# A fused transformer block in fp32: how value sums are turned for the projection, and how keys get into block diagonals

### Which function is being tuned?

```python
C = 256; H = 16; D = C // H; TOPK = 16; HID = 1024
m = silu(mod) @ w_ada + b_ada        # split into shift, scale and gate for S, C and M
# S, for each sequence (128 rows are one window)
qkv = (_ln(x) * (1 + sc_msa) + sh_msa) @ w_qkv + b_qkv
attn = softmax(q k^T / sqrt(D))      # per head
x = x + (concat_heads(attn @ v) @ w_so + b_so) * g_msa
# C
q = (_ln(x) * (1 + sc_mca) + sh_mca) @ w_q + b_q
k, v = split(context @ w_kv + b_kv)
top_s, top_i = top_k(q k^T / sqrt(D), TOPK)
x = x + (concat_heads(softmax(top_s) @ v[top_i]) @ w_co + b_co) * g_mca
# M
u = (_ln(x) * (1 + sc_mlp) + sh_mlp) @ w_m1 + b_m1
x = x + (silu(u[..., :HID]) * u[..., HID:] @ w_m2 + b_m2) * g_mlp
# L
q = _ada_ln(x) @ Wq + bq
k, v = split(_ada_ln(ctx) @ Wkv + bkv)
x = x + concat_heads(softmax(q k^T / sqrt(D)) @ v) @ Wp + bp
```

### What does the change do?

The value sums are no longer turned on TensorE. VectorE transposes the 128x512 result of "sum" straight out of PSUM in blocks of 32x32 and takes the reciprocal of the denominators ("flip"), GpSimd multiplies ("divide"), and VectorE transposes the 128x256 quotients in blocks into the layout of the projection ("flop"). For the blocks to land in the order of the channels, a strip now holds other pairs of head and half, so the order of heads within `quad`, the rows of the output weights and the value biases are as in the reference. The keys are written by ScalarE from PSUM straight into `k_blocks`, twice for each half of the channels, with a per-partition scale `half` of ones and zeros; the transfers, `k_t` and the zeroing are gone. The whole table `DUE` is new. Of `DUE` only two of the steps of S are shown.

```diff
 DUE = {
...
-    "sum S": (3359, 4622, 5563, 6489, 7333, 8177, 9025, 10332, 10826, 11281, 14176, 15711, 17934, 20780, 24478, 28415,),
-    "proj S": (4052, 5190, 6280, 7124, 7968, 8768, 9692, 10926, 11780, 12253, 15619, 16526, 19700, 23165, 26546, 30166,),
+    "sum S": (3127, 3547, 5575, 6931, 7178, 9183, 10601, 12128, 16505, 19713, 26238, 30780, 34632, 35309, 40052, 43093,),
+    "proj S": (3647, 4560, 6117, 8240, 8984, 10257, 11742, 14117, 19621, 22575, 28487, 33125, 38515, 39531, 41710, 45290,),
...
 }
 ENGINE = {
-    "sync": ("cond", "bias", "ada", "w", "rowpack", "bp", "ldx", "ldk", "ldt", "place", "rows", "rows_out", "store"),
-    "gpsimd": ("rstd", "norm", "skip", "mask", "split", "resid", "glu", "skip_rows"),
-    "scalar": ("mod", "query_out", "value_out", "keys_out", "copy", "rowmax", "exp", "sum_out", "turnsum_out",
-               "proj_out", "tanh", "lin_b", "lin_a"),
-    "vector": ("stats", "max", "first", "second", "divide", "silu", "last", "silu_cond", "bias_fix", "mod_add",
+    "sync": ("cond", "bias", "ada", "w", "rowpack", "bp", "ldx", "ldk", "ldt", "rows", "rows_out", "store"),
+    "gpsimd": ("rstd", "norm", "skip", "mask", "split", "divide", "resid", "glu", "skip_rows"),
+    "scalar": ("mod", "query_out", "value_out", "keys_out", "copy", "rowmax", "exp", "proj_out", "tanh", "lin_b", "lin_a"),
+    "vector": ("stats", "max", "first", "second", "flip", "flop", "silu", "last", "silu_cond", "bias_fix", "mod_add",
                "gate_add", "const_add"),
-    "tensor": ("turn", "query", "value", "keys", "scores", "turnmax", "tscores", "sum", "turnraw", "turnsum", "proj", "up",
+    "tensor": ("turn", "query", "value", "keys", "scores", "turnmax", "tscores", "sum", "proj", "up",
                "modulate", "gates", "bias_proj", "const_proj"),
 }
...
@@ -274,8 +264,7 @@
             **{f"turn {k}": (f"mod {k}",) for k in KINDS},
             **{f"query {k}": (f"query_out {k}",) for k in "SCL"}, "value S": ("value_out S",),
             **{f"keys {k}": (f"keys_out {k}",) for k in "CL"},
-            **attentions("turnmax", ["rowmax"]), **attentions("sum", ["sum_out"]),
-            **attentions("turnraw", ["divide"]), **attentions("turnsum", ["turnsum_out"]),
+            **attentions("turnmax", ["rowmax"]), **attentions("sum", ["flip"]),
             **{f"proj {k}": (f"proj_out {k}",) for k in "SCM"}, "proj L": ("last L",),
             **{f"up {w} {h}": (f"lin_{w} {h}",) for w in "ab" for h in range(2)},
...
-        kt_homes = Homes(3, {"query_out S": ("place S",), "keys_out C": ("place C",), "keys_out L": ("place L",)})
-        block_homes = Homes(8, attentions("place", ["tscores"]))
+        block_homes = Homes(8, {"query_out S": ("tscores S",), "keys_out C": ("tscores C",),
+                                     "keys_out L": ("tscores L",)})
         v_homes = Homes(7, {"value_out S": ("sum S",), "keys_out C": ("sum C",), "keys_out L": ("sum L",)})
...
-        raw_homes = Homes(2, attentions("sum_out", ["turnraw"]))
-        div_homes = Homes(2, attentions("divide", ["turnsum"]))
-        sum_t_homes = Homes(2, attentions("turnsum_out", ["proj"]))
+        flip_homes = Homes(2, attentions("flip", ["divide"]))
+        div_homes = Homes(2, attentions("divide", ["flop"]))
+        sum_t_homes = Homes(2, attentions("flop", ["proj"]))
         proj_homes = Homes(2, {f"proj_out {k}": (f"resid {k}",) for k in "SCM"})
...
-                elif verb == "place":
-                    keys = "query_out S" if k == "S" else f"keys_out {k}"
-                    for s, n in emptied(block_homes, name, i):
-                        sp.wait_ge(s, n)
-                    sp.wait_ge(blocks_zeroed, 1)
-                    sp.wait_ge(*after(keys, i))
-                    s, kt = block_homes.at[name, i], kt_homes.at[keys, i]
-                    for h in range(8):
-                        at = slice(D * h, D * h + D)
-                        sp.dma_start(k_blocks[at, s, :, h % 2, :], k_t[at, kt]).then_inc(placed[s], 16)
                 elif verb == "rows_out":
...
+                elif verb == "divide":
+                    f = flip_homes.at[f"flip {k}", i]
+                    s = div_homes.at[name, i]
+                    for s_, n in emptied(div_homes, name, i):
+                        pool.wait_ge(s_, n)
+                    pool.wait_ge(*after(f"flip {k}", i))
+                    src = flipped[:, f].rearrange("p (a c) (b r) -> p a (c b) r", a=2, b=4)[:, :, :, 0:D]
+                    inv = inverse[:, f].rearrange("p (a n) -> p a n", a=2).unsqueeze(3).broadcast_to([P, 2, 8, D])
+                    nc.gpsimd.tensor_tensor(divided[:, s].rearrange("p c b a d -> p a (c b) d"), src, inv,
+                                            ALU.mult).then_inc(done[verb], 1)
                 elif verb == "resid":
...
             nc.scalar.activation(silu_t[:], cond[:], ACT.Tanh, scale=0.5).then_inc(cond_tanh, 1)
-            act.wait_ge(zeros_ready, 1)
-            nc.scalar.copy(k_blocks[:].rearrange("p s c a t -> p (s c a t)"),
-                           zero[:].broadcast_to([P, 8 * CK * 2 * P])).then_inc(blocks_zeroed, 1)
+
+            def put_keys(kind, s, d, first):
+
+                for c in range(CK):
+                    for h in range(2):
+                        n = CK * "SCL".index(kind) + c
+                        e = nc.scalar.activation(k_blocks[:, s, c, h], d[:, first + P * c:first + P * c + P], ACT.Identity,
+                                                 scale=half[:, h:h + 1], bias=k_bias_half[:, h, n:n + 1])
+                return e
 
...
                     act.wait_ge(*after("bias_fix"))
                     act.wait_ge(*after(f"query {k}", i))
                     if k == "S":
-                        for c in range(CK):
-                            nc.scalar.activation(k_t[:, kt, c], d[:, P * (2 + c):P * (3 + c)], ACT.Identity,
-                                                 bias=k_bias[k][:, c:c + 1])
+                        put_keys(k, block_homes.at[name, i], d, C)
                     for c in range(CK):
                         e = nc.scalar.activation(q_t[:, s, c], d[:, P * c:P * c + P], ACT.Identity, scale=0.25,
                                                  bias=q_bias[k][:, c:c + 1])
@@ -688,16 +679,15 @@
...
                     d = dense[dense_homes.at[f"keys {k}", i]]
-                    for s, n in emptied(kt_homes, name, i):
+                    for s, n in emptied(block_homes, name, i):
                         act.wait_ge(s, n)
                     for s, n in emptied(v_homes, name, i):
                         act.wait_ge(s, n)
                     act.wait_ge(ones_ready, 3)
+                    act.wait_ge(half_ready, 3)
                     act.wait_ge(*after("bias_fix"))
                     act.wait_ge(*after(f"keys {k}", i))
-                    for c in range(CK):
-                        nc.scalar.activation(k_t[:, kt_homes.at[name, i], c], d[:, P * c:P * c + P], ACT.Identity,
-                                             bias=k_bias[k][:, c:c + 1])
+                    put_keys(k, block_homes.at[name, i], d, 0)
                     nc.scalar.copy(v_aug[:, v_homes.at[name, i], :, 0:D],
                                    d[:, C:2 * C].rearrange("p (h d) -> p h d", d=D)).then_inc(done[verb], 1)
...
                     act.wait_ge(*after(f"tscores {k}", i))
                     nc.scalar.activation(exps[:, exp_homes.at[f"tscores {k}", i], int(g)].rearrange("p j t -> p (j t)"),
                                          quad[int(g)][:], ACT.Exp).then_inc(done[verb], 1)
-                elif verb == "sum_out":
-                    d = dense[dense_homes.at[f"sum {k}", i]]
-                    for s, n in emptied(raw_homes, name, i):
-                        act.wait_ge(s, n)
-                    act.wait_ge(loaded["rows_out"], 16)
-                    act.wait_ge(*after(f"sum {k}", i))
-                    nc.scalar.copy(raw[:, raw_homes.at[name, i]].rearrange("p j t -> p (j t)"),
-                                   d[:]).then_inc(done[verb], 1)
-                elif verb == "turnsum_out":
-                    d = dense[dense_homes.at[f"turnsum {k}", i]]
-                    for s, n in emptied(sum_t_homes, name, i):
-                        act.wait_ge(s, n)
-                    act.wait_ge(*after(f"turnsum {k}", i))
-                    nc.scalar.copy(sums_t[:, sum_t_homes.at[name, i]].rearrange("p c t -> p (c t)"),
-                                   d[:, 0:C]).then_inc(done[verb], 1)
...
+                    nc.vector.tensor_reduce(half_part[:], ident[:].rearrange("p (n d) -> p n d", d=D),
+                                            AX.X, ALU.add).then_inc(half_ready, 1)
+                    dve.wait_ge(half_ready, 1)
+                    nc.vector.tensor_reduce(half[:], half_part[:].rearrange("p (g a) -> p a g", a=2),
+                                            AX.X, ALU.add).then_inc(half_ready, 1)
+                    dve.wait_ge(half_ready, 2)
```

(163 more changed lines are left out.)

### What does the profiler show before the change?

The page is one execution under the profiler, slowest core; times in us unless marked ns, Lnnn a source line. Parts: engine busy times, 40 slices in busy tenths (PEclk is TensorE's granted clock), DMA queues, the critical chain, the costliest instruction groups (busy, mean ns, idle before and its releaser), DMA issues.

```text
span 665.0 us, 22417 instructions
## 1 busy us (share of the span) xinstructions
PE 628.1 (94%) x7896; PEld 539.8 (81%) x7896; DVE 419.3 (63%) x1987; ACT 415.9 (63%) x1139; POOL 365.2 (55%) x781
## 2 busy tenths in 40 slices
PE   5995699999999999999999999999999999999975
PEld 5774488787888988888888989888988888889954
DVE  2432354598998969395939597688659498431341
ACT  4352363685967766758668667675766766756723
POOL 4423487437558685747465584736737564744330
PEclk9998698999999999999999999999999999999997
DMA  8418612122111111201011110111110100100000
GB/s 290 157 27 272 219 45 57 34 68 58 47 37 56 36 49 27 56 18 59 17 54 50 45 58 19 51 33 54 45 30 27 52 25 17 51 17 18 17 26 17
DMA packets 41087, 38.80 MB, mean 58 GB/s; under 512 B 8560, under 2 KB 32240, under 8 KB 40976
## 3 DMA queue, kind: packets, MB, share of 16 engines
q1 hardware_dynamic: 40976, 37.37, 19.0%
HBM read 28.85 MB, written 2.20 MB: 47 GB/s over the span
## 4 chain that ended last, share of the span: by engine, by line
PE 86%; SPq 4%; issue 3%; ACT 2%; DMA 2%; POOL 1%; DVE 1%; ACTq 0%; DVEq 0%; POOLq 0%
PE dense L1092 18%; PE dense L1078 8%; PE dense L979 8%; PE quad L1035 8%; PE quad L1013 7%; PE dense L1059 7%; PE dense L1084 6%; PE dense L997 4%; PE dense L1000 4%; SPq L520 4%; PE dense L970 3%; PE dense L1065 3%; PE quad L1046 2%; PE dense L1071 2%; PE quad L1040 2%
## 5 line engine op out<-in xcount | busy, mean ns | idle before, releaser
L725 ACT ACTIVATE exps<-quad 128x512 f32<-128x512 f32 x192 | 103.4, 612 | 48.5 <-PE quad L1040 25.4
L1092 PE MATMUL dense<-h_t,w_m 128*128 128x128 f32 x1024 | 123.0, 277 | 0.0
L1092 PEld LDWEIGHTS dense<-h_t,w_m 128*128 128x128 f32 x1024 | 118.3, 192 | 3.3 <-issue 2.6
L846 DVE TENSOR_REDUCE row_max<-quad 128x4 f32<-128x512 f32 x128 | 80.2, 681 | 45.0 <-PE quad L1013 44.7
L645 ACT ACTIVATE arena<-dense,bias_cols 128x128 f32<-128x128 f32 x256 | 73.4, 375 | 33.3 <-PE dense L1092 32.2
L626 POOL TENSOR_TENSOR arena<-arena 128x512 f32<-128x512 f32 x32 | 41.2, 1289 | 76.4 <-ACT arena L645 75.8
L862 DVE MATCH_REPLACE8 arena<-top,arena 128x128 f32<-128x128 f32 x256 | 67.7, 275 | 0.0
L875 DVE MATCH_REPLACE8 arena<-next,arena 128x128 f32<-128x128 f32 x256 | 67.6, 275 | 0.0
L859 DVE MAX8 top<-arena 128x8 f32<-128x128 f32 x256 | 55.4, 278 | 18.3 <-ACT arena L713 18.3
L1035 PE MATMUL quad<-q_t,k_blocks 32*128 32x128 f32 x1536 | 60.6, 290 | 1.6 <-DVE row_max L846 0.9
L1013 PE MATMUL quad<-k_blocks,q_t 32*128 32x256 f32 x768 | 57.4, 414 | 3.2 <-issue 2.3
(11 more groups left out here) (113 smaller groups left out, 1256.4 us busy)
## 6 DMA issues: line engine op xcount, KB each, us to landing
k_blocks<-k_t SPq DMA_DIRECT2D x384, 16.0 KB, 1.8
rows_S<-rows_dram SPq DMA_DIRECT2D x16, 256.0 KB, 3.3
rows_C<-rows_dram SPq DMA_DIRECT2D x16, 256.0 KB, 3.3
rows_M<-rows_dram SPq DMA_DIRECT2D x16, 256.0 KB, 3.3
w_m<-in_L_xcond_w_m SPq DMA_DIRECT2D x3, 1024.0 KB, 9.9
x<-in_x SPq DMA_DIRECT2D x16, 128.0 KB, 4.1
ctx_t<-in_ctx_t SPq DMA_DIRECT2D x16, 128.0 KB, 3.0
ctx_in<-in_ctx SPq DMA_DIRECT2D x16, 128.0 KB, 2.4
```

Of the source, the lines that this page charges most:

```text
L725: nc.scalar.activation(exps[:, exp_homes.at[f"tscores {k}", i], int(g)].rearrange("p j t -> p (j t)"), quad[int(g)][:], ACT.Exp).then_inc( ...
L846: nc.vector.tensor_reduce(row_max[:, max_homes.at[f"scores {k}", i], int(g)], quad[int(g)][:].rearrange("p (h t) -> p h t", t=P), AX.X, AL ...
L1092: e = nc.tensor.matmul(d[:, P * j:P * j + P], w_m1[:, c, at:at + P], h[:, c], start=(c == 0), stop=(c == CK - 1))
```

### How fast was the old version?

| what | before |
|---|---|
| median of 3 runs | 667.54 us (665.94 to 669.17) |
| the profiled execution: its time, its span | 667.15 us, 665.0 us |
| mean granted TensorE clock | 0.979 |
| busy: TensorE matmul (PE) | 628.1 us, 94% |
| busy: TensorE weight load (PEld) | 539.8 us, 81% |
| busy: VectorE (DVE) | 419.3 us, 63% |
| busy: ScalarE (ACT) | 415.9 us, 63% |
| busy: GpSimd (POOL) | 365.2 us, 55% |
| transfers k_t to k_blocks | 384 of 16 KB, median 1.8 us from issue to landing |

### What did the forecast say?

The prediction took TensorE to bound the kernel where the change acts: 667.5 - 40 (transposes) - 5 (start) + 12 (waits) = 634 us, 8 in 10 between 617 and 650 us.

### Faster or slower?

Faster: a run takes 6.1% less time than it did.

The changed kernel takes 626.85 us, median of 4 (624.16 to 630.04), the kernel before 667.4 us in the same comparison: a ratio of 0.939 with a 95% interval of 0.934 to 0.944, about 40.6 us faster (interval: where the ratio lies with 95% confidence). The profiled execution after took 627.52 us with a span of 625.7 us.

A forecast was written before the change was run, and what follows sets the result against it.

The forecast's parts named there:

- transposes off TensorE: On TensorE: 288 fp32 transposes leave, 32 us at bare pace, 49.2 us by busy time of groups; taken as 40 us.
- less idle time in the first 100 us: At the start: without the issue of key transfers on SyncE, about 5 us come back.
- more idle time later: Value sums to projection cross VectorE, GpSimd and VectorE, and the static order is new: more TensorE waits, charged 12 us.
- The block transpositions: On VectorE, per attention: 0.7 us for 512 columns and 0.4 us for 256, estimated from the reduction's 681 ns.
- the case in which they run several times slower: fp32 block transposition costs 2.5 us per attention more; VectorE gains 120 us and holds projections back: about 680 us.
- ScalarE was said to hardly change: On ScalarE: two copies traded for two more writes of keys, so its load hardly changes.
- the static order: The order of steps is new, so more waits of TensorE show; part of the 12 us charge.

### Why was the prediction right?

The changed kernel took 626.85 us; the forecast was 634 us with a range of 617 to 650. The main cause is as forecast: 288 fp32 transposes left TensorE, which bounds the kernel. With six transposes per attention added back to the changed kernel, and nobody waiting for them, it took 656.3 us: they are worth 29.5 of the 40.6 us. But the terms of the sum were off in both directions, one was missing, and so was one condition; that the sum came within 7.2 us of the result is in part luck.

The two profiled executions are 39.3 us apart, and their TensorE times add up to that:

| | forecast | between the profiles |
|---|---|---|
| transposes off TensorE | -40 us | -29.0 us |
| less idle time in the first 100 us | -5 us | -9.8 us |
| more idle time later | +12 us | +6.1 us |
| other busy time of TensorE | none | -6.6 us |

- The transposes were put at 40 us, between 32 us by their pace in the chain that ended last (0.11 us each) and 49 us by the busy time of their groups. Added back, they cost 29.5 us, 0.102 us each, just below the low bound. The pace was close to the right price. The busy time of a group counts the overlap with its neighbours twice: the TensorE groups of the kernel before add up to 707 us, where the engine is busy 628.1. The price may be a little low, since the old transposes came four and two at a time and those added back six at a time.
- The start was put at 5 us, for the issue of the key transfers and a late load that held TensorE. The keys written directly in the old kernel and the old order, with nothing else changed, gave 5.8 us (662.5 against 668.2). Between before and after, TensorE's idle time in the first 100 us fell from 21.5 to 11.8 us, 9.8 us, and the granted clock from 60 to 100 us rose from 0.81 to 0.96. How much of this is the order and how much the clock wasn't separated.
- The waits were charged 12 us, because the way from the value sums to the projection now crosses VectorE, GpSimd and VectorE. After the first 100 us TensorE's idle time rose by 6.1 us, from 15.4 to 21.5, of which 4.5 us lie between 100 and 200 us, where VectorE is busy 92.9 of 100 us. That this way is the reason isn't shown: with the keys alone changed, and the values still turned on TensorE, the idle time after the first 100 us rose as much, to 21.4 us. The charge was 5.9 us too large and the credit for the transposes 11 us too large, so half of that error cancelled.
- The term that was missing is 6.6 us of TensorE's busy time. With the 288 transposes added back, TensorE runs as many instructions as before the change and is busy 621.5 us in place of 628.1. The granted clock, 0.990 against 0.979 in these executions, is one candidate, the grouping of the transposes another; no run separates them.
- The block transpositions were put at 0.7 and 0.4 us; they take 0.713 and 0.438 us, so the case in which they run several times slower did not come. VectorE rose by 30 us, to 449.5, as estimated. The margin was smaller than I took it for: with the long transposition done twice, 34 us more work on VectorE, the kernel took 644.5 us, 17.6 us more.
- ScalarE was said to hardly change. Its busy time fell by 5.7 us, but a key write with a scale per partition takes 480 ns where one with the bias alone took 379 ns. It cost nothing: with two larger writes per attention and no bias ScalarE had 28.6 us less to do and the kernel took 628.1 us.
- What the prediction treated as a risk only, the static order, is a condition of most of the gain. The same new code in the old order took 653.3 us, 26.5 us more than in the new one. In that order six transposes per attention more on TensorE cost only 11.5 us (664.9 us), so 18 us of what was taken away were not gained there: TensorE's busy time fell less, its idle time rose by 9.2 us, and its mean granted clock fell from 0.987 to 0.977. The chain that ended last ran through TensorE for 59% of the span instead of 81%. The value sums changed alone, with transfers and old order kept, gave nothing: 669.2 us, a ratio of 1.001 (0.998 to 1.004).
- The new order in turn needs the keys without transfers. With the transfers put back into it the kernel took 715.4 us. Eight issues of 0.59 us and 1.8 us of landing make an estimated 6.5 us, and in 15 of 48 attentions the new order plans less between keys and scores. With the keys of those 15 written directly and the other 33 still transferred it took 645.4 us. So the removal of the transfers is worth 5.8 us in the old order and 88.5 us in the new one, where it is what lets the scores follow so closely.

In short: 29.5 us of TensorE work, and 11 us from less waiting at the start and less busy time of TensorE beside the transposes, minus some new waits. The new order is worth 8.5 us when TensorE carries the 288 transposes (664.9 against 656.3 us) and 26.5 us without them, so most of its worth lies in letting the shorter TensorE program run without gaps. A version of the new order with the values still turned on TensorE wasn't tried. Each attention would need three turns of the four `dense` buffers where it now needs one, and no run shows whether the new order has room for them.

### What carries over to other kernels?

Price work that leaves a saturated engine by its pace within the chain that ended last, not by the busy time of its group, and check the price by adding instructions of the same kind whose result nobody waits for. Look at the granted clock of every execution before a difference is put down to waits or to work. Where a static order drives the engines, a change of code and a change of order aren't separable terms: judge each part in both orders before calling it useless. And before a slow path is put back, compare its length with the smallest room the order leaves for it, not with the mean share of its queue.

### What did the runs show of the hardware?

- A fp32 block transposition on VectorE reads PSUM at about the pace of a reduction: 713 ns for 128x512 against 683 ns. The Trainium skill ("VectorE: DVE Perf Modes", section "The three transpose paths") says that VectorE transposes in 32x32 blocks only. No trace shows the size of the blocks; the code relies on it, with four heads in strips of 32 partitions.
- A scale per partition on ScalarE costs about 100 ns an instruction: 480 ns for 128x128 with scale and bias, 379 ns with the bias alone; 484 ns for a copy of 128x256 with scale, 389 ns for one without. The Trainium skill ("ScalarE: Activation LUTs", section "What ACT_TABLE_LOAD costs") gives about 93 ns for each such operand; the trace agrees.
- The same multiply of 128x256 takes 645 ns on GpSimd (31 us in all) and 460 ns on VectorE (22 us in all). The kernel took 626.9 us with the one and 628.1 us with the other, a difference that can't be told from none.
- TensorE's granted clock, as the mean of all executions, was lower in several kernels that kept it waiting longer: 0.989 in the changed kernel (33.2 us idle in the profiled execution), 0.977 with the same code in the old order (44.6 us idle), 0.958 with the value sums alone changed (58.5 us idle), 0.931 with the transfers put back into the new order (92.9 us idle). It doesn't follow the sum of the idle time alone: the kernel before has 0.973 at 36.9 us idle. There TensorE was busy 2.57 of 5 us from 55 to 60 us, and from 65 to 70 us its granted clock was 0.50, the lower of its two levels (1.2 of 2.4 GHz).
